# Softmax sums by products with ones on TensorE, a split copy of the probabilities, and eight tiles for moved values

## The diff under test

The sums of the exponentials are no longer accumulated by ScalarE. TensorE multiplies the transposed probabilities with a tile of ones, which gives the sums already spread over partitions in PSUM, and VectorE takes the reciprocal from there; its inversion of the columns, the products with the identity and ScalarE's copy of the spread reciprocals go. VectorE copies the first half of the transposed probabilities (two of four groups) and ScalarE the second, between the exponentials of the next set of heads. The tiles for moved values become eight instead of four.

```diff
-VRING = 4
+VRING = 8
...
+            pool.memset(unit[:, :], 1.0)
...
                 n = (j - 2) // 2
                 if j % 2 == 0 and 0 <= n < NT:
+                    dve.wait_ge(s_sum, n + 1)
+                    v.reciprocal(rbc[n % 2], psr).then_inc(s_rbc, 1)
+                    wait(dve, s_wo, n - 1)
                     dve.wait_ge(s_rbc, n + 1)
-                    dve.wait_ge(s_pv, 2 * n + 2)
-                    wait(dve, s_wo, n - 1)
                     v.tensor_tensor(ot[n % 2]..., pso..., rbc[n % 2]..., ALU.mult).then_inc(s_ot, 1)
-                n = j // 2
-                if j % 2 == 0 and 0 <= n < NT:
-                    dve.wait_ge(s_e, 2 * n + 2)
-                    wait(dve, s_rs, n - 1)
-                    v.reciprocal(rinv[n % 2], rsum[n % 2]).then_inc(s_rl, 1)
                 if 0 <= j < NU:
                     dve.wait_ge(s_pt, j + 1)
-                    wait(dve, s_pv, 2 * (j // GSZ - 2) + 2)
-                    v.tensor_copy(pts[0:PR, (j // GSZ) % 2, j % GSZ].rearrange("p (r k) -> p r k", r=2), pspt[0:PR]).then_inc(s_pc, 1)
+                    wait(dve, s_sum, j // GSZ - 1)
+                    v.tensor_copy(pts[0:PR, (j // GSZ) % 2, j % GSZ, 0:4 * P], pspt[0:PR, 0]).then_inc(s_pc, 1)
...
-            def exponent(u):
-                n, h = u // GSZ, u % GSZ
-                act.wait_ge(s_max, u + 1)
-                wait(act, s_rl, n - 1)
-                for g in range(G):
-                    p = runs(prob[u % SRING][:, g], WR)
-                    e = a.activation(p, p, ACT.Exp, bias=nmax[u % SRING][:, g:g + 1], scale=-1.0,
-                                     accum_out=rsum[n % 2][:, G * h + g:G * h + g + 1])
-                e.then_inc(s_e, 1)
+            def exponent(u, g):
+                p = runs(prob[u % SRING][:, g], WR)
+                return a.activation(p, p, ACT.Exp, bias=nmax[u % SRING][:, g:g + 1], scale=-1.0)
...
                 if 0 <= j < NU:
-                    exponent(j)
+                    act.wait_ge(s_max, j + 1)
+                    exponent(j, 0)
+                    exponent(j, 1)
+                u = j - 1
+                if 0 <= u < NU:
+                    act.wait_ge(s_pt, u + 1)
+                    wait(act, s_sum, u // GSZ - 1)
+                    a.copy(pts[0:PR, (u // GSZ) % 2, u % GSZ, 4 * P:8 * P], pspt[0:PR, 1]).then_inc(s_pch, 1)
+                if 0 <= j < NU:
+                    exponent(j, 2)
+                    exponent(j, 3).then_inc(s_e, 1)
...
-                n = (j - 2) // 2
-                if j % 2 == 0 and 0 <= n < NT:
-                    act.wait_ge(s_rs, n + 1)
-                    wait(act, s_ot, n - 1)
-                    a.copy(rbc[n % 2], psr).then_inc(s_rbc, 1)
...
             def probs(u):
...
                 for g in range(G):
+                    if g == 2:
+                        wait(pe, s_pch, u)
...
             def values(n):
                 pe.wait_ge(s_pc, 2 * n + 2)
-                pe.wait_ge(s_rbc, n + 1)
+                pe.wait_ge(s_pch, 2 * n + 2)
                 wait(pe, s_ot, n)
...
-            def spread_recips(n):
-                pe.wait_ge(s_rl, n + 1)
-                wait(pe, s_ot, n)
+            def sums(n):
                 for h in range(GSZ):
-                    for g in range(G):
-                        last = mm(psr[HD * g:HD * (g + 1), P * h:P * (h + 1)],
-                                  rinv[n % 2][:, G * h + g:G * h + g + 1].broadcast_to([P, HD]), ident, start=True, stop=True)
-                last.then_inc(s_rs, 1)
+                    for c in range(2):
+                        for g in range(G):
+                            first = P * (2 * g + c)
+                            last = mm(psr[HD * g:HD * (g + 1), P * h:P * (h + 1)], unit[0:PR], pts[0:PR, n % 2, h, first:first + P],
+                                      start=(c == 0), stop=(c == 1))
+                last.then_inc(s_sum, 1)
...
-                n = (j - 1) // 2
-                if j % 2 == 1 and 0 <= n < NT:
-                    spread_recips(n)
...
                 if j % 2 == 0 and 0 <= n < NT:
                     values(n)
+                    sums(n)
```

More of the change, by code:

```diff
@@ L113, in build @@
         small = sb("small", [P, 512])
+        unit = sb("unit", [P, HD])
         smalli = sb("smalli", [P, 320], I32)
@@ L191, in build @@
         nmax = [cut(G) for _ in range(SRING)]
-        rsum = [cut(GSZ * G) for _ in range(2)]
-        rinv = [cut(GSZ * G) for _ in range(2)]
         kv_i, con_i, sub_i, f_i, s_i, row_i = (smalli[:, k:k + 1] for k in range(6))
@@ L249, in build @@
             "scores", "maxima", "probs", "probs_transposed", "probs_t_ready", "pv_done"))
-        s_rl, s_rs, s_rbc, s_ot, s_wo, s_w23 = (sem(n) for n in (
-            "sum_recips", "recips_spread", "recips_copied", "o_normed", "wo_done", "mix23_ready"))
+        s_sum, s_rbc, s_ot, s_wo, s_w23 = (sem(n) for n in (
+            "prob_sums", "sum_recips", "o_normed", "wo_done", "mix23_ready"))
+        s_pch = sem("second_probs_t_ready")
         s_x2, s_l2, s_x4 = (sem(n) for n in ("x2_ready", "mix23_done", "x4_ready"))
```

## What the kernel has to compute

```python
x = x + L0(x, conditions, weights)             # einsum('bct,bcd->bdt'), matrix chosen per batch
q, k, v = rope(rms(x Wq)), rope(rms(x Wk)), x Wv
k_blocks, v_blocks = caches with the rows of k, v written at (blk, off)
scores = einsum('bghtd,bgsd->bghts', q, k_all) * 256 ** -0.5
scores = where(pos - 128 < kpos <= pos, scores, -inf)
p = softmax(scores, axis=-1)
o = einsum('bghts,bgsd->bghtd', p, v_all)
x = x + einsum('bto,do->btd', o, Wo)
x = x + L2(x, subjects, weights)               # as L0
x = x + L3(x, subjects, weights, bias)         # as L0, with a bias
```

## Where the time went without the edit

| | |
|---|---|
| time, median of 3 runs | 455.0 us (453.95 to 456.25) |
| profiled execution, its own time | 449.91 us |
| its span | 448.1 us |
| PE busy | 365.5 us (82%) |
| VectorE busy | 285.8 us (64%) |
| ScalarE busy | 248.1 us (55%) |
| GpSimd busy | 208.7 us (47%) |
| chain that ended last | DMA 36%, PE 15%, issue 11%, GpSimd 5% |
| mean granted clock of TensorE | 0.929 |

### Profiler output for the unedited kernel

One profiled execution on the slowest core, in us unless ns is written; L12 is line 12 of the kernel. 1 busy time (PEld: TensorE's weight loads), 2 busy tenths in 40 slices (PEclk: granted clock), 3 DMA queues, 4 the chain that ended last, 5 costly groups with the idle time before them and its releaser, 6 DMA issues.

```text
span 448.1 us, 15974 instructions
## 1 busy us (share of the span) xinstructions
PE 365.5 (82%) x6026; PEld 244.9 (55%) x6026; DVE 285.8 (64%) x1021; ACT 248.1 (55%) x912; POOL 208.7 (47%) x239
## 2 busy tenths in 40 slices
PE   1409799999979698889887979679869897889885
PEld 0205466666644375666565656456647675656663
DVE  4880999889992275647474656655664573755772
ACT  3854477776652564744464745665563744655561
POOL 3204556458735544445355454644554455544200
PEclk9999999999999798989698989998996996988997
DMA  7999715112211855655756646675565655665430
GB/s 233 413 346 357 236 39 158 41 37 77 79 59 55 175 119 135 146 134 124 125 135 142 156 113 135 155 156 135 131 145 141 141 131 125 142 150 137 101 80 26
DMA packets 71068, 63.44 MB, mean 142 GB/s; under 512 B 28283, under 2 KB 63147, under 8 KB 70480
## 3 DMA queue, kind: packets, MB, share of 16 engines
q0 software_dynamic: 20608, 31.64, 27.4%
q1 hardware_dynamic: 47600, 27.43, 24.1%
q10 hardware_dynamic: 2784, 3.35, 2.3%
HBM read 58.02 MB, written 15.76 MB: 165 GB/s over the span
## 4 chain that ended last, share of the span: by engine, by line
DMA 36%; PE 15%; issue 11%; POOL 5%; DVE 1%; POOLq 0%; ACT 0%; DVEq 0%
DMA win<-cache,widx 27%; DMA win<-fresh,widx 9%; POOL win L351 4%; PE banks L859 4%; PE banks L891 3%; PE banks L875 3%; PE banks L840 2%; PE banks L850 2%; PE banks L884 1%; DVE work L628 1%; POOL win L344 1%; DMA fresh<-work,toki 1%; PE banks L897 0%; POOLq L351 0%; POOLq L344 0%
## 5 line engine op out<-in xcount | busy, mean ns | idle before, releaser
L351 POOL DMA_INDIRECT win<-fresh,widx x64 | 67.6, 1056 | 116.1 <-DMA win<-cache,widx 101.5
L722 ACT ACTIVATE work<-work 128x176 f32<-128x176 f32 x256 | 109.4, 431 | 0.7 <-DVE work L597 0.6
L628 DVE COPY work<-banks 96x1024 f32<-96x1024 f32 x64 | 78.1, 1221 | 37.7 <-PE banks L859 37.1
L714 ACT COPY work<-banks 128x352 f32<-128x352 f32 x64 | 28.7, 449 | 115.4 <-PE banks L840 115.2
L597 DVE CUSTOM_DVE_ANT_0 work<-banks,masks 128x176 f32<-128x176 f32 x256 | 71.4, 334 | 15.6 <-PE banks L850 15.0
L344 POOL DMA_INDIRECT win<-cache,widx x64 | 67.2, 1049 | 26.1 <-issue 21.0
L859 PE MATMUL banks<-cst,work 128*96 128x128 f32 x512 | 78.3, 303 | 0.0
L859 PEld LDWEIGHTS banks<-cst,work 128*96 128x96 f32 x512 | 61.7, 139 | 4.6 <-issue 1.4
L840 PE MATMUL banks<-cst,win 88*128 88x88 f32 x256 | 33.4, 255 | 37.7 <-DMA win<-fresh,widx 37.1
L811 PE MATMUL banks<-wqkv_sb,work 128*128 128x512 f32 x128 | 60.8, 598 | 0.0
L840 PEld LDWEIGHTS banks<-cst,win 88*128 88x128 f32 x256 | 23.8, 147 | 56.1 <-issue 54.5
(11 more groups left out here) (136 smaller groups left out, 507.7 us busy)
## 6 DMA issues: line engine op xcount, KB each, us to landing
work<-win SPq DMA_DIRECT2D x256, 48.0 KB
fresh<-win SPq DMA_DIRECT2D x2, 2048.0 KB, 9.4
out<-work SPq DMA_DIRECT2D x32, 128.0 KB
xall<-x SPq DMA_DIRECT2D x2, 1024.0 KB, 14.0
fresh<-work ACTq DMA_DIRECT2D x1, 2048.0 KB, 27.6
xall<-x SPq DMA_DIRECT2D x1, 2048.0 KB, 19.7
d_w<-xmix SPq DMA_DIRECT2D x2, 512.0 KB, 4.4
win<-cache,widx POOLq DMA_INDIRECT x64, 5.4
```

What stands on the lines that cost most here:

```text
L351: pool.indirect_dma_start(out=win[0:WP, r].rearrange("p o e -> p (o e)"), out_offset=None, in_=partv[1], in_offset=bass.IndirectOffsetOnAx ...
L628: v.tensor_copy(pts[0:PR, (j // GSZ) % 2, j % GSZ].rearrange("p (r k) -> p r k", r=2), pspt[0:PR]).then_inc(s_pc, 1)
L722: e = a.activation(p, p, ACT.Exp, bias=nmax[u % SRING][:, g:g + 1], scale=-1.0, accum_out=rsum[n % 2][:, G * h + g:G * h + g + 1])
```

## Expected

The prediction took GpSimd's gather loop as the bound and summed 455 us, +1 us behind the last gather and +3 us for value moves to about 458 us, range 447 to 468.

## On the chip

New time over old: 1.244, so slower.

The changed kernel takes 561.91 us (median of 4 runs, 559.5 to 567.57) against 454.48 us for the kernel before: 1.244 times as long (95% interval 1.235 to 1.253). The profiled execution took 559.5 us with a span of 557.4 us. Medians here are over all executions of a kernel; ratios and intervals leave out the slow ones, over 1.5% above its fastest, and compare with the kernel before on the same chip.

What follows compares the result with a forecast made beforehand.

Steps and rivals of the forecast that it cites:

- the whole rearrangement fall into slack: In the changed stage: shorter VectorE copy, lost accumulator reads and lost value waits go into slack; none shortens the gather loop.
- The gather loop: GpSimd's own loop, four gathers then a wait for old rows, sets the pace: 8.82 us between first issues.
- 0.64 us more was forecast: On PE: 32 records where 16 took 0.64 us, so 0.64 us more a pair, held by PE's slack.
- add a little: Behind the last gather: the reciprocal on the larger tile lengthens the chain a little, with no size of its own.
- about +1 us was forecast: Behind the last gather: halved copies give back some 1.8 us, four rounds of sums take 2.6 us, reciprocal a little.
- The +3 us for the value moves: In the gather loop: eight tiles start value moves earlier, deeper in old rows' landing; 0.1 us a pair, 28 pairs.
- 1.3 us was the estimate: In the DMA traffic: with eight tiles a batch of value moves starts an estimated 1.3 us earlier.

## Review

### Why the prediction was wrong

The kernel became 24.4% slower (561.91 against 454.48 us, interval 23.5 to 25.3%) where 458 us, with 447 to 468, was forecast.

**The main cause is where ScalarE's half of the copy stands.** It was put between the second and third exponential of a step, and it waits for transposes that TensorE makes at the end of the step before. ScalarE works through its program in order, so two exponentials whose input was there (the first two of the same step had ended at 351.55 us, these began at 354.94 us) and the copy of the transposed keys behind them wait too; and TensorE's last mix and projection wait for that copy of the keys, because they write to the PSUM bank that it empties. TensorE and ScalarE so take turns: TensorE stood 48.7 us ahead of the last mixes and 30.4 us ahead of the projections for ScalarE in the stage from 170 to 540 us, and not at all before. Not all of the 30.4 us need be ScalarE's doing: the projection also waits for the normalisation behind the long reciprocal, and in the turn that the timeline shows this ended only 0.31 us before the copy of the keys (355.74 and 356.05 us). Three runs show it: the split copy alone, put into the kernel before in the same place, made it 22.8% slower; the changed kernel with that copy moved behind the exponentials and the keys was 4.7% slower instead of 24.4%; and with VectorE doing the whole copy it took 476.39 us in one run.

The Trainium skill, in "TensorE: Matmul & The Clock Gate", section "Architectural detail: the array is 16× 32×32, not 1× 128×128", says that ScalarE and VectorE handle their queues strictly first in, first out. The trace agrees: the second two exponentials began 3.39 us after the first two had ended, behind the copy and its wait of 2.90 us.

**The step that failed** is the one that let the whole rearrangement fall into slack: the shorter copy on VectorE, the accumulator reads that ScalarE loses and the waits that the products with the values lose. It named what VectorE and ScalarE save, put the new copy on ScalarE at nothing without a reason, and never asked what that copy waits for and what stands behind it. The idle time that ScalarE and TensorE had in the profile before was real, but it was no protection: an engine with 55% busy time can be made a link in a ring by one wait in its program. The gather loop, rightly named as the bound before (9.26 us a group), was assumed to stay the bound; the ring takes 11.15 us a group at the full clock and 12.48 us on average, so the gathers became followers.

**The clock added to it.** Of 26 groups of the changed kernel, from 193.09 us to 517.68 us, ten ran at a granted clock of 1.00 (2.4 GHz) and took 11.14 to 11.26 us each; over all 26 a group took 12.48 us, and the clock of the stage was 0.87 of full, falling to 1.2 GHz in parts. Two neighbours show the price: the group from 242.14 us, at 0.87, took 12.73 us with TensorE busy for 9.22 us; the next, at 1.00, took 11.15 us with 7.64 us, 1.58 us less of both. So by estimate some 1.3 us (12.48 less 11.15) of the 3.28 us that a group lost came with the lower clock. Eight transposes took 1.08 us at 353.34 us and 1.94 us at 379.51 us. With ScalarE's copy moved last, the clock was 0.96 from 180 to 400 us. The kernel before had 0.90 there, so it may have lost time to the lower clock as well; how much is not shown.

**The reciprocal was a mis-sized term.** The prediction let the larger tile "add a little" on TensorE's way to the projection, at the end only. It takes 1.76 us where the reciprocal of eight columns took 0.19 us, that is by estimate (1758 - 193) / (256 - 8) = 6.3 ns for each further column, and it stands between the sums and the projection in every group. With ScalarE's copy moved out of the way it is on the chain, a group takes 9.84 us on average against 9.20 us before, and the kernel is 4.7% slower, which alone would have left the forecast range; the four groups at the end, for which about +1 us was forecast, take 33.0 us there against 27.0 us. With the reciprocal replaced by a copy of the same size (0.42 us, inversion left out) it took 0.998 times the kernel before (0.994 to 1.003). So what was left is the length of this instruction. The Trainium skill, in "VectorE: DVE Perf Modes", section "First, the fixed hardware budget", calls the reciprocal an iterative division with a repeat count of 8; the direction agrees (1758 ns against 424 ns for a copy of the same tile), and no run here shows the count.

**What was right, and a term that was not.** The sums cost TensorE 0.44 us more a group (1.08 against 0.64 us at the full clock; 0.64 us more was forecast), and its slack holds them: they are still in the kernel that ran as fast as before. The +3 us for the value moves, that with eight tiles they start earlier and run into the landing of the old rows, failed in its second half. Put alone into the kernel before, eight tiles let the moves start some 2.1 us earlier (0.46 against 2.52 us behind the store of the output; 1.3 us was the estimate), but the wait for the old rows did not grow: 3.31 us each against 3.66 us. The kernel took 0.996 times as long (0.990 to 1.001), which excludes +3 us, or 0.7%; the medians, 451.39 and 449.66 us, lie 1.7 us apart. What holds the moves then is the store, which stands among them in SyncE's program and waits for the group's result.

**How the parts add up.** From 24.4% slower, moving the copy brings it to 4.7%, and taking the long reciprocal away as well to 0.998 times. Eight tiles and products with ones stay in that last kernel.

### What to carry to other kernels

Before work is moved to an engine with idle time, read which wait it brings, what stands behind it in that engine's program, and who waits for that; if the last is the engine that the wait is for, the two engines take turns. Put such work behind everything that others wait for: here the same copy cost nearly 90 us more in one place than in the other in ScalarE's program. Then check that an earlier transfer delays anything before it gets a price: here moves that began 2 us earlier cost nothing that shows. An instruction of a kind seen only on a few columns has no price for many columns: look for another row, or give the term a wide bound.

### What the runs showed of the hardware

VectorE's reciprocal of 128x256 fp32 out of PSUM takes 1758 ns, a copy of the same tile 424 ns and the product of two such tiles 425 ns, so at this size it is about four times the price. The reciprocals of 128x8 and 128x12, from SBUF, took 193 and 228 ns in the kernel before. ScalarE's exponential of 128x176 kept its 434 ns without the accumulator (431 ns with it). Two in a row take 0.77 us after, so by estimate the second starts about 0.34 us behind the first; with the accumulator four started 0.43 us apart. Leaving out the reads, listed with 190 ns each, gave 0.1 us each by this estimate.
